# The offset convolution of a 7x7 deformable branch, over pairs of rows with a shared product

### What does this kernel compute?

```python
def deform_block(x, ow, ob, dw, pw, pb, K):
    pad = K // 2
    offsets = conv2d(x, ow, ob, pad)            # 128 -> 2*K*K channels, KxK taps
    out = deform_depthwise(x, offsets, dw, K, pad)
    return conv2d(out, pw, pb, 0)

c3, c5, c7 = jnp.split(x, 3, axis=1)
out3 = deform_block(c3, ..., 3)
out5 = deform_block(c5, ..., 5)
out7 = deform_block(c7, ..., 7)
out = jnp.concatenate([out3, out5, out7], axis=1)
return out * se_weight(out, fc1_w, fc2_w)
...
x = x + _L1_conv_ref(_gn(x), ...)
```

### Which lines change?

The 7x7 convolution of an image is computed for even rows y = 2i and odd rows y = 2i+1, 16 rows of each, so that a chain again fills 512 pixels. With x[r] the input rows and w[d] the rows of the weights, pairs of taps share products: the chain ODD multiplies the even input rows by w[2a] - w[2a+1] (a = 0 to 2) and by w[6] (28 taps), EVENS multiplies sums of neighbouring input rows by w[2a] (28 taps), ODDS sums of neighbouring rows by w[2a+1] (21 taps). Even output rows are EVENS - ODD, odd ones ODDS + ODD. This makes 77 taps of an image in place of 98. `hp` now holds, without padding columns, 33 rows of sums and the 16 even rows, made by `pad_sums`; `owd` holds the weight differences. ODD is copied to `odd7`, the two others are combined with it into alternate rows of `off`; both halves of an image are reduced and stored together after EVENS. Stage 0 now has ODD and ODDS of the first image (28 + 21 taps), stage 1 EVENS of it and the three chains of the second (28 + 77).

```diff
-CONV_UNITS = {0: [(2, 0)], 1: [(2, 1), (2, 2), (2, 3)], 2: [...]}
-CONV_FROM = {0: 4, 1: 0, 2: 90}
-CONV_TO = {0: 124, 1: 330, 2: 620}
+ODD, EVENS, ODDS = range(3)
+CONV_UNITS = {0: [(2, (ODD, 0)), (2, (ODDS, 0))], 1: [(2, (EVENS, 0)), (2, (ODD, 1)), (2, (ODDS, 1)), (2, (EVENS, 1))],
+              2: [(0, 0), (0, 1), (0, 2), (0, 3), (1, 0), (1, 1), (1, 2), (1, 3)]}
+CONV_BANKS = {0: [0, 1], 1: [0, 1, 0, 1], 2: [0, 1] * 4}
+CONV_FROM = {0: 2, 1: 0, 2: 90}
+CONV_TO = {0: 132, 1: 330, 2: 620}
+HALVES7 = KS[-1] // 2 + 1
+ROWS7 = H // 2
+SUMS7 = 2 * ROWS7 + 1
+HELD7 = SUMS7 + ROWS7
+def steps_of(gj, unit):
+    K = KS[gj]
+    if gj < 2:
+        return [divmod(tap, K) for tap in inner_first(K)]
+    kind, _ = unit
+    return [(a, dx) for a in (1, 0, 2, 3)[:HALVES7 - (kind == ODDS)] for dx in (3, 0, 1, 2, 4, 5, 6)]
+def rows7(kind, a):
+    last = ROWS7 + (kind == EVENS)
+    return max(0, 1 - a), min(ROWS7, last + 1 - a)
...
-        hp = a.sb("hp", [P, 2, PW, PW])
+        hp = a.sb("hp", [P, 2, HELD7, W])
+        owd = a.sb("owd", [P, HALVES7 - 1, KS[-1] * 2 * T7])
+        odd7 = a.sb("odd7", [M7, HALF])
...
             else:
-                last = e.matmul(bank_of(u[1])[0:M, :].rearrange("p (a b) -> p a b", b=W)[:, a0:z0, a1:z1], ow[:, (dy * K + dx) * M:(dy * K + dx + 1) * M],
-                                hp[:, s, r0 + a0:r0 + z0, c0 + a1:c0 + z1], start=(k == 0), stop=(k == K * K - 1))
+                (kind, s), a = unit, dy
+                a0, z0 = rows7(kind, a)
+                r0 = {EVENS: 0, ODDS: ROWS7 + 1, ODD: SUMS7}[kind] + a - 1
+                row = 2 * a + (kind == ODDS)
+                weights = owd[:, a, dx * M:(dx + 1) * M] if kind == ODD and a + 1 < HALVES7 else ow[:, (row * K + dx) * M:(row * K + dx + 1) * M]
+                last = e.matmul(bank_of(u[1])[0:M, :].rearrange("p (a b) -> p a b", b=W)[:, a0:z0, a1:z1], weights,
+                                hp[:, s, r0 + a0:r0 + z0, a1 + left:z1 + left], start=(k == 0), stop=(k == len(steps) - 1))
...
+        def take_odd(e, u):
+            filled(e, u)
+            e.tensor_copy(odd7[:], bank_of(u[1])[0:M7, :]).then_inc(s_cu[u[1]].sem, 1)
+            used(e, u)
+        def take_rows(e, kind, u, uses):
+            for r in range(2):
+                e.wait_ge(s_st[r].sem, s_st[r].at(uses * 16))
+            filled(e, u)
+            rows = off[:].rearrange("p r n -> p (r n)").rearrange("p (i o c) -> p i o c", o=2, c=W)[:, :, kind == ODDS, :]
+            e.scalar_tensor_tensor(rows, bank_of(u[1])[0:M7, :].rearrange("p (i c) -> p i c", c=W), ob[:, 2:3], odd7[:].rearrange("p (i c) -> p i c", c=W),
+                                   ALU.add, ALU.add if kind == ODDS else ALU.subtract).then_inc(s_cu[u[1]].sem, 1)
+            used(e, u)
+        def extremes(e, s):
+            for r in range(2):
+                for dst, red, neg in ((0, ALU.min, True), (1, ALU.max, False)):
+                    last = e.tensor_reduce(mx[:, dst, 2 * s + r:2 * s + r + 1], off[:, r, :], AX, red, negate=neg)
+                last.then_inc(s_red.sem, 1)
...
-        def pad(e, g, gns, loads):
-            e.wait_ge(s_x.sem, s_x.at(loads * 16))
-            tick(e)
+        def pad_sums(e):
+            rows = xin[:].rearrange("p s (i o c) -> p s i o c", o=2, c=W)
             for s in range(2):
-                norm_of(e, hp[:, s, RM:RM + H, RM:RM + W], xin[:, s, :].rearrange("p (a b) -> p a b", a=H), gns[g][s]).then_inc(s_hp.sem, 1)
+                e.tensor_copy(hp[:, s, SUMS7:HELD7, :], rows[:, s, :, 0, :])
+                e.tensor_tensor(hp[:, s, ROWS7 + 1:SUMS7, :], rows[:, s, :, 0, :], rows[:, s, :, 1, :], ALU.add)
+                e.tensor_tensor(hp[:, s, 1:ROWS7, :], rows[:, s, 0:ROWS7 - 1, 1, :], rows[:, s, 1:ROWS7, 0, :], ALU.add)
+                e.tensor_copy(hp[:, s, 0, :], rows[:, s, 0, 0, :])
+                e.tensor_copy(hp[:, s, ROWS7, :], rows[:, s, ROWS7 - 1, 1, :]).then_inc(s_hp.sem, 1)
...
-                e.wait_ge(s_ws.sem, s_ws.at(7))
+                rows = ow[:, 0:(K7 - 1) * K7 * M7].rearrange("p (a o m) -> p a o m", a=HALVES7 - 1, o=2)
+                e.tensor_tensor(owd[:], rows[:, :, 0, :], rows[:, :, 1, :], ALU.subtract).then_inc(s_ws.sem, 1)
+                e.wait_ge(s_ws.sem, s_ws.at(8))
...
-                            pad(e, 2, gns, 3)
+                            normalise_pair(e, 2, gns, 3, 8)
+                            pad_sums(e)
...
```

More of the change, by code:

```diff
@@ L1378 @@
 RING_AT = (0, 0, 1)
-CONV_UNITS = {0: [(2, 0)], 1: [(2, 1), (2, 2), (2, 3)], 2: [(0, 0), (0, 1), (0, 2), (0, 3), (1, 0), (1, 1), (1, 2), (1, 3)]}
-CONV_FROM = {0: 4, 1: 0, 2: 90}
-CONV_TO = {0: 124, 1: 330, 2: 620}
+ODD, EVENS, ODDS = range(3)
+CONV_UNITS = {0: [(2, (ODD, 0)), (2, (ODDS, 0))], 1: [(2, (EVENS, 0)), (2, (ODD, 1)), (2, (ODDS, 1)), (2, (EVENS, 1))],
+              2: [(0, 0), (0, 1), (0, 2), (0, 3), (1, 0), (1, 1), (1, 2), (1, 3)]}
+CONV_BANKS = {0: [0, 1], 1: [0, 1, 0, 1], 2: [0, 1] * 4}
+BLOCKS_BEFORE = (0, 0, 4)
+BLOCKS_OF = {0: [], 1: [(2, 0), (2, 1), (2, 2), (2, 3)], 2: CONV_UNITS[2]}
+CONV_FROM = {0: 2, 1: 0, 2: 90}
+CONV_TO = {0: 132, 1: 330, 2: 620}
 CONV_GAP = 56
@@ L1413, in __init__ @@
         self.items = KS[g] ** 2 * ITEMS1
-        self.bank = [0, 1] * 2 + ([1] * SE_UNITS + [0] if g == 0 else [c % 2 for c in range(len(own))])
+        self.bank = [0, 1] * 2 + ([1] * SE_UNITS if g == 0 else []) + CONV_BANKS[g]
         self.prior = []
@@ L1420, in __init__ @@
         self.conv0 = len(self.bank) - len(own)
-        order = [(c, k) for c, (gj, _) in enumerate(own) for k in range(KS[gj] ** 2)]
+        order = [(c, k) for c, of in enumerate(own) for k in range(len(steps_of(*of)))]
         rest = order[CONV_AHEAD[g]:]
@@ L1429, in __init__ @@
             self.at.setdefault(pos, []).append((c, k))
-            if k == KS[own[c][0]] ** 2 - 1:
+            if k == len(steps_of(*own[c])) - 1:
                 self.evac[pos + EVAC] = c
-        self.over = {k + 3: own[c][0] for k, c in self.evac.items() if own[c][1] == 3}
-        self.store = {min(k // ITEMS1 + 5, KS[g] ** 2): c for k, c in self.evac.items()}
-        assert len(self.evac) == len(self.store) == len(own)
+        ends = {k: own[c] for k, c in self.evac.items()}
+        self.over = {k + 3: gj for k, (gj, unit) in ends.items() if unit in (3, (EVENS, 1))}
+        self.store = {min(k // ITEMS1 + 5, KS[g] ** 2): [2 * unit[1], 2 * unit[1] + 1] if gj == 2 else [CONV_UNITS[g].index((gj, unit))]
+                      for k, (gj, unit) in ends.items() if gj < 2 or unit[0] == EVENS}
+        assert len(self.evac) == len(own) and sum(len(c) for c in self.store.values()) == len(BLOCKS_OF[g])
 P0 = Plan(0, FIRST_UNITS, (FIRST_UNITS // 2, FIRST_UNITS // 2))
@@ L1442 @@
 USES = [P2.used1[b] - P0.used0[b] for b in range(2)]
-CONVS_BEFORE = (0, 1, 4)
-CONVS_PAIR = 12
+BLOCKS_PAIR = 12
 NEAR = ROWB
@@ L1714, in layer1 @@
     M7 = 2 * T7
-    RM = KS[-1] // 2
+    K7 = KS[-1]
+    RM = K7 // 2
     PW = W + 2 * RM
@@ L1800, in conv_matmul @@
         def conv_matmul(e, gj, unit, k, u):
-            K = KS[gj]
+            K, steps = KS[gj], steps_of(gj, unit)
             M, far = 2 * K * K, RM - K // 2
[L1803 to L1807, removed]
+            dy, dx = steps[k]
+            left = dx - K // 2
+            a1, z1 = max(0, -left), min(W, W - left)
             if K in LO_ROW:
+                s, n = divmod(unit, 2)
+                up = dy - K // 2
+                a0, z0 = max(0, -up - 16 * n), min(16, H - up - 16 * n)
+                r0, c0 = n * 16 + dy + far, dx + far
                 M = stacked_cols(K)
@@ L1813, in conv_matmul @@
                     last = e.matmul(into, ows[:, at_w:at_w + M], hs[:, s, r0 + a0:r0 + z0, c0 + a1:c0 + z1, t],
-                                    start=(k == 0 and t == 0), stop=(k == K * K - 1 and t == 1))
+                                    start=(k == 0 and t == 0), stop=(k == len(steps) - 1 and t == 1))
             else:
-                last = e.matmul(bank_of(u[1])[0:M, :].rearrange("p (a b) -> p a b", b=W)[:, a0:z0, a1:z1], ow[:, (dy * K + dx) * M:(dy * K + dx + 1) * M],
-                                hp[:, s, r0 + a0:r0 + z0, c0 + a1:c0 + z1], start=(k == 0), stop=(k == K * K - 1))
-            if k == K * K - 1:
+                (kind, s), a = unit, dy
[5 more added lines that the diff above has]
+                                hp[:, s, r0 + a0:r0 + z0, a1 + left:z1 + left], start=(k == 0), stop=(k == len(steps) - 1))
+            if k == len(steps) - 1:
                 last.then_inc(s_pu.sem, 1)
@@ L1825, in take_offsets @@
             filled(e, u)
[L1826 to L1830, removed]
-                    tick(e)
-                e.scalar_tensor_tensor(off[0:M, r, :], bank_of(u[1])[lo:lo + M, :], 1.0 / LO_UP, off[0:M, r, :], ALU.mult, ALU.add).then_inc(s_cu[u[1]].sem, 1)
-            else:
-                e.tensor_scalar(off[0:M, r, :], bank_of(u[1])[0:M, :], ob[0:M, gj:gj + 1], None, ALU.add).then_inc(s_cu[u[1]].sem, 1)
```

(61 more changed lines are left out.)

### Where does the old version spend its time?

How to read it: one execution, slowest core, us unless ns; L and a number is a source line. 1 busy time by engine, 2 the same in 40 slices (tenths; PEclk the granted TensorE clock), 3 DMA queues, 4 the chain that set the end, 5 groups by cost and what they waited for, 6 DMA issues and landing times. The chain is left out here.

```text
span 6145.0 us, 119455 instructions
## 1 busy us (share of the span) xinstructions
PE 5578.4 (91%) x45628; PEld 3896.2 (63%) x45628; DVE 4809.9 (78%) x10108; ACT 3894.9 (63%) x5359; POOL 612.8 (10%) x772
## 2 busy tenths in 40 slices
PE   5999999999986998999989999899999996999798
PEld 2545454554543567886668875678756885655688
DVE  5988888888884889998889898898888996334333
ACT  3767777776770667886678876688856995211242
POOL 2111111111202101001011001110110000000000
PEclk9999999999998998999999999999999998999898
DMA  4222221221212655555455556455645564111798
GB/s 150 61 57 52 68 63 48 63 62 46 68 38 84 139 119 126 126 125 139 116 125 126 119 119 147 110 131 122 141 113 127 129 141 139 42 42 42 176 239 196
DMA packets 196238, 656.95 MB, mean 107 GB/s; under 512 B 62742, under 2 KB 64590, under 8 KB 152960
## 3 DMA queue, kind: packets, MB, share of 16 engines
q1 hardware_dynamic: 171312, 598.49, 39.7%
q0 software_dynamic: 24320, 50.37, 3.3%
HBM read 535.84 MB, written 62.15 MB: 97 GB/s over the span
## 5 line engine op out<-in xcount | busy, mean ns | idle before, releaser
L2439 PE MATMUL b_near_p<-b_near_work,b_near_hkt 64*128 64x144 f32 (+37 forms) x27520 | 2078.6, 305 | 181.1 <-DVE b_near_acc L2311 88.9
L2439 PEld LDWEIGHTS b_near_p<-b_near_work,b_near_hkt 64*128 64x128 f32 x27520 | 1937.7, 192 | 428.7 <-DVE b_near_work L2384 263.8
L2384 DVE TENSOR_TENSOR b_near_work<-b_near_work 128x140 f32<-128x140 f32 (+26 forms) x5312 | 1606.9, 357 | 167.4 <-PE b_near_p L2439 64.5
L2282 ACT ACTIVATE b_near_work<-b_near_work,b_near_mcol 128x512 f32<-128x512 f32 (+6 forms) x1328 | 765.3, 648 | 773.0 <-DVE b_near_work L2384 598.6
L2286 ACT ACTIVATE b_near_work<-b_near_work,b_near_mrow 128x544 f32<-128x544 f32 (+6 forms) x1328 | 762.6, 646 | 0.0
L539 ACT ACTIVATE a_ex<-a_p_t 128x1024 f32<-128x1024 f32 x512 | 523.7, 1023 | 363.6 <-PE a_p_t L477 362.5
L614 DVE TENSOR_REDUCE a_nm<-a_p_x 128x1 f16<-128x1024 f32 x512 | 626.1, 1223 | 148.2 <-PE a_p_x L466 141.4
L2311 DVE SCALAR_TENSOR_TENSOR b_near_acc<-b_near_p,b_near_dwc,b_near_acc 128x323 f32<-128x323 f32 (+14 forms) x1088 | 629.4, 581 | 116.9 <-PE b_near_p L2439 110.8
L1816 PE MATMUL b_near_p<-b_near_hp,b_near_ow 128*98 128x480 f32 (+14 forms) x1568 | 669.9, 568 | 0.0
L620 DVE TENSOR_TENSOR a_el<-a_ex,a_eh 128x1024 f16<-128x1024 f32 x512 | 622.8, 1216 | 7.9 <-ACT a_eh L544 6.9
L544 ACT CAST a_eh<-a_ex 128x1024 f16<-128x1024 f32 x512 | 535.4, 1046 | 50.9
(11 more groups left out here) (225 smaller groups left out, 5439.9 us busy)
## 6 DMA issues: line engine op xcount, KB each, us to landing
b_near_work<-sampling_positions_near SPq DMA_DIRECT2D x664, 512.0 KB, 6.5
d_win<-merged_kernels SPq DMA_DIRECT2D x192, 263.0 KB, 6.9
b_near_xin<-x SPq DMA_DIRECT2D x21, 1024.0 KB, 9.3
a_xr<-in_x SPq DMA_DIRECT2D x12, 1536.0 KB, 6.5
a_xh<-in_x SPq DMA_DIRECT2D x9, 1536.0 KB, 6.4
x<-a_xr SPq DMA_DIRECT2D x9, 1536.0 KB, 5.7
b_near_xr<-x SPq DMA_DIRECT2D x13, 1024.0 KB, 15.6
x<-b_near_xr SPq DMA_DIRECT2D x13, 1024.0 KB, 5.3
```

Source lines behind the costliest of these rows:

```text
L2282: last = e.activation(rx[:, u, xo[c]:xo[c + 1]].rearrange("p (a b) -> p a b", a=H), pp[:, b, 1, :].rearrange("p (a b) -> p a b", a=H)[:, : ...
L2384: e.tensor_tensor(S[:, k % NS, 0:(r1 - r0) * w].rearrange("p (a b) -> p a b", b=w), rx[:, u, xo[cc]:xo[cc + 1]].rearrange("p (a b) -> p a ...
L2439: last = e.matmul(G[:, a0 - top:z0 - top, c0 - left:c1 - left], hkt[64 * s:64 * s + 64, SIDE * cr + cc, :], S[64 * s:64 * s + 64, k % NS, ...
```

### What were the times without the change?

| | before |
|---|---|
| median of 3 runs | 6155.11 us |
| span of the profiled execution | 6145.0 us |
| PE busy | 5578.4 us (91%) |
| DVE busy | 4809.9 us (78%) |
| ACT busy | 3894.9 us (63%) |
| POOL busy | 612.8 us (10%) |
| 7x7 convolution matmuls (L1816) | 1568 instructions, 669.9 us busy, mean 568 ns |

### What did the forecast say?

TensorE was taken to limit the 5x5 stage until VectorE's 183 us became the floor. A gain of 100 us in four pairs, against an opening of 6 us, partly hidden, led to 6062 us, between 6030 and 6105.

### What happened to the run time?

The edit saved 1.5% of the run time.

The changed kernel takes 6062.45 us (median of 4 runs, 6054.87 to 6070.46) against 6157.8 us before (4 runs, 6153.82 to 6163.48): ratio 0.9852, interval 0.9838 to 0.9865. Its profiled execution spans 6059.5 us, 85.5 us less than that of before. The medians lie 95.3 us apart: the profiled execution of the kernel before, 6145.0 us, ran faster than all four of its timed ones here. What follows compares the two profiled executions, so it accounts for the 85.5 us.

The account below looks back on a forecast made before the run.

Parts of the forecast that it names:

- the gain per pair would be less than the taps' own time: 5x5 stage: 42 taps are 36 us per pair, but VectorE at 183 us as the floor leaves 25 us.
- The mis-sized term: 5x5 stage: window of 220 us falls to about 195 us, a gain of 25 us per pair, 100 us in all.
- GpSimd's sums stay hidden: Last taps of the 7x7 stage: normalising and sums add about 10 us more GpSimd work per pair, expected hidden.
- The opening: Before any sampling: normalising, row sums and weight differences on VectorE cost an estimated 6 us, partly hidden.
- The strongest way to slower: Late GpSimd sums, strided additions and late double store delay next stages over 25 us per pair: 6175 us.
- the main term: 5x5 stage: 42 fewer convolution taps per pair gain 25 us per pair, 100 us in all.

### Why the total was right, and two of its terms were not

**The main cause: 42 convolution taps less per pair in a stage that TensorE limited.** With the changed kernel's other parts kept and 42 taps of TensorE's work put back into the 5x5 stage of each pair, the kernel took 6144.52 us, against 6062.45 us for the change as it is (timed at another time) and 6151.84 us for the kernel before, timed beside it. So about 82 us of the gain are this one thing, and the traces say the same: the 5x5 stages became 81.9 us longer together, of the 88.5 us that they had lost. The taps put back are narrower than the mean tap (450 columns), so they give back a little less than was taken; whether that is all of the 6.6 us is not shown. The gain is 95.3 us by the medians of the first comparison and 89.4 us against the 6151.84.

**That the gain per pair would be less than the taps' own time: right, and shown.** The prediction took 36 us of taps per pair and expected 25 us of them, since VectorE's 181 of 220 us would become the floor. The 5x5 stage fell by 20.2 to 23.6 us per pair, 88.5 us in all where 100 were forecast. With 21 of the 42 taps put back the kernel rose by 22 us, with all 42 by 82 us: the first half climbs in TensorE's new slack, the second half is paid. In the second pair's stage TensorE's busy time goes 223.7, 236.1, 254.2 us with 0, 21 and 42 additional taps, VectorE's stays at 237.8 to 241.2, and the stage takes 253.9, 261.1, 275.4. The stage stands 16 to 21 us above the fuller engine in each case, the kernel before included (276.8 against 255.9); for a stage of this kernel an estimate is the larger sum and that distance.

**The mis-sized term: 88 in place of 100.** The forecast took 195 us for a window of 220, 12 us above VectorE's 183: this distance was a guess. Over the whole stage it is 16 us (253.9 against 237.8 us). Besides, TensorE's busy time fell by 32.2 us per stage (255.9 to 223.7) and not by the 36.3 us of 42 times 0.865. How the missing 2 to 5 us per pair divide between these two is not shown. The convolution's taps kept their price: 105 of them now take 90.1 us, 0.858 us each, by these groups of the changed kernel in the first 225 us of the stage:

```profile
L2512 PE MATMUL b_near_p<-b_near_work,b_near_hkt 64*128 64x196 f32 (+17 forms) x1442 | 114.6, 308 | 19.4 <-DVE b_near_acc L2375 18.0 <-DVE b_near_work L2457 1.2
...
L1853 PE MATMUL b_near_p<-b_near_hp,b_near_ow 128*98 128x480 f32 (+10 forms) x168 | 70.7, 562 | 0.0
...
L1853 PE MATMUL b_near_p<-b_near_hp,b_near_owd 128*98 128x480 f32 (+6 forms) x42 | 19.4, 606 | 0.0
```

The sampling matmuls between them cost a little more: the stage's 1600 are busy 131.7 us in place of 129.2, and with 21 and 42 taps put back 129.5 and 130.1 us. Why is not shown.

**The step that failed: GpSimd's sums stay hidden, since it has little to do there.** They were in time, but not free: the 7x7 stages of the first three pairs became 17.5 us longer together. The larger part is VectorE held up by GpSimd. In the changed kernel's 7x7 stage of the second pair, where GpSimd prepares the third, the additions stand so in the list of work in order of time (start, duration):

```profile
3485.63 0.61 POOL L1950 COPY b_near_hp<-b_near_xin 128x512 f32<-128x512 f32 x1
3486.20 1.27 POOL L1951 TENSOR_TENSOR b_near_hp<-b_near_xin 128x512 f32<-128x512 f32 x1
3486.39 2.75 DVE L2457 TENSOR_TENSOR b_near_work<-b_near_work 128x272 f32<-128x272 f32 x2
...
3487.43 1.41 POOL L1952 TENSOR_TENSOR b_near_hp<-b_near_xin 128x480 f32<-128x480 f32 x1
```

Two products of VectorE take 2.75 us beside two additions of GpSimd. The groups by form (count, busy us, mean ns) of the 10 us that hold the additions (first two lines) and of the 10 us from 3470 us on, ahead of them (last two):

```profile
L2457 DVE TENSOR_TENSOR b_near_work<-b_near_work 128x272 f32<-128x272 f32 x4 | 5.0, 1292 | 0.0
...
L2457 DVE TENSOR_TENSOR b_near_work<-b_near_work 128x224 f32<-128x224 f32 x2 | 1.8, 914 | 0.0
...
L2457 DVE TENSOR_TENSOR b_near_work<-b_near_work 128x272 f32<-128x272 f32 x6 | 2.4, 441 | 0.0
...
L2457 DVE TENSOR_TENSOR b_near_work<-b_near_work 128x224 f32<-128x224 f32 x4 | 1.4, 393 | 0.0
```

A product of 272 columns takes 1292 ns in place of 441. Beside the four additions four products take 1387, 1439, 840 and 1503 ns, 3.1 us more than the same four before. A fifth, of 224 columns, takes 1449 ns beside GpSimd's addition of the grid, which the sums have pushed back to this place; the same product took 381 ns before. So the stage slips by 4.2 us in each of the three pairs; with every addition of rows made twice it slipped by another 3.8 to 3.9 us per pair and the kernel took 6071.76 us. The Trainium skill says in "SBUF — State Buffer", section "Who interferes with whom", that a VectorE instruction with two SBUF inputs contends with a GpSimd instruction that reads SBUF; by that rule the trace agrees for the additions. For GpSimd's normalising, which reads SBUF as well, it agrees only in part: while one ran for 3.94 us (3481.63 to 3485.57 us), VectorE's products of 176 columns took 326 ns, as in the stretch without it (341 ns). Of the 117 products that ran beside such a normalising alone in the changed kernel, 12 took 0.56 to 0.84 us longer. One is this, at 3218.12 us; the same product of the last pair, with no normalising beside it, took 347 ns:

```profile
L2457 DVE TENSOR_TENSOR b_near_work<-b_near_work 128x180 f32<-128x180 f32 x1 | 1.2, 1177 | 0.0
```

The kernel before has 12 such products too, so they do not add to the 17.5 us.

The rest of the 17.5 us, 2 to 3 us in the first and the second pair, goes with the clock. About 135 us into this stage the granted clock falls to half (1.2 of 2.4 GHz) for 10 us in the kernel before and in the changed kernel's third pair, and for 17 us in the changed kernel's first two. From 130 us into the stage on, 30 us, changed kernel, first and third pair:

```profile
core 0: us, PE busy (x) PEld busy (x) DVE busy (x) ACT busy (x) POOL busy (x), PEclk, DMA share, GB/s
...
2468.70:2498.70 30.00, 25.68 (x252) 23.31 (x251) 27.18 (x61) 19.91 (x29) 5.12 (x3) 0.72 0.50 125
...
4038.50:4068.50 30.00, 25.48 (x298) 23.10 (x296) 29.23 (x64) 21.52 (x30) 5.24 (x3) 0.83 0.51 127
```

With TensorE busy for the same 25.5 us, 252 matmul instructions are done at a mean clock of 0.72 and 298 at 0.83. In the 130 us ahead of it TensorE was busy 120.3 and 121.0 us, at a granted clock of 0.98 and 0.97. The length of the dip changed between the variants as well (10 us in the first pair with 21 taps back, 17 us with 42). In the one profile of the kernel before all three dips last 10 us, so whether the change makes long ones more frequent is open. What decides the length was not tried.

**The step that was missing: the 3x3 stage.** It had 49 taps before and after, and no gain was priced; it became 17.3 us shorter in all. Putting its convolution back to the old places gave 4.0 us of them back and left the kernel at 6062.32 us. What moved out of it is the end of a half image: two reductions of 0.68 us, the grid's addition on GpSimd, and the store. The traces show where the rest lies in the second pair. Item by item (by the start of VectorE's products) and with the convolution at its old places, the stage is 1.2 us ahead of the kernel before up to item 134, 2.4 us from item 135 on and 3.0 us from item 139 to the end. The first step of these two is the reductions, the second a product of VectorE beside the grid's addition. The groups by form of 2880.1 to 2885.7 us before:

```profile
L1837 DVE TENSOR_REDUCE b_near_mx<-b_near_off 98x1 f32<-98x512 f32 x2 | 1.3, 680 | 0.0
...
L2384 DVE TENSOR_TENSOR b_near_work<-b_near_work 128x99 f32<-128x99 f32 x1 | 0.8, 843 | 0.0
```

and the same product in the changed kernel (2863.7 to 2866.4 us), which has neither the reductions nor the addition here:

```profile
L2457 DVE TENSOR_TENSOR b_near_work<-b_near_work 128x99 f32<-128x99 f32 x1 | 0.3, 255 | 0.0
```

So the change, which adds holds of VectorE by GpSimd in the 7x7 stage, takes one away here, 0.6 us per pair. The first 1.2 us are not explained, and none of this was tried alone.

The store has a visible effect too, but behind this stage. The order of the transfer queue at the end of the second pair's 3x3 stage, before:

```profile
2884.10 0.36 SPq L1851 DMA_DIRECT2D sampling_positions_near<-b_near_off  x1
2884.51 2.79 SPq L1855 DMA_DIRECT2D b_near_work<-sampling_positions_near  x4
```

and after:

```profile
2859.19 0.39 SPq L2082 DMA_DIRECT2D x<-b_near_xr  x1
2859.62 3.56 SPq L1912 DMA_DIRECT2D b_near_work<-sampling_positions_near  x4
```

Before, the reads of the 5x5 stage's first positions stood in the queue behind a store that waited for eviction, extremes and grid: they went out at 2884.51 us, 5.1 us ahead of the stage's start at 2889.6. After, nothing is stored here, and they go out at 2859.62, 10.5 us ahead of 2870.1. VectorE's wait at the head of the 5x5 stage falls from 6.7 us to 3.1 us. This lead does not last: with the convolution at its old places the second pair is 6.9 us ahead at the first product of the 5x5 stage and 2.9 us at the fourteenth, no more than the 3.0 us at the end of the 3x3 stage. One place where it goes is a VectorE instruction of 736 columns that meets GpSimd's clearing of `acc` only now, in the changed kernel:

```profile
2875.62 1.80 POOL L2315 MEMSET b_near_acc<- 128x2048 f32 x1 [76.96 <-PE b_near_p L2007]
...
2876.62 1.20 DVE L2364 TENSOR_SCALAR b_near_work<-b_near_work 128x736 f32<-128x736 f32 x1
```

Before it took 0.54 us, with no work of GpSimd beside it.

**The opening: right.** 6 us were estimated for normalising in place, the sums and the weight differences on VectorE, partly hidden. The first stage starts 5.2 us later, of which 1.3 us lie ahead of layer 1, so the opening costs 3.9 us. 3.5 us of them are copies and sums between the normalising and the next eviction (1982.07 to 1985.55 us). The differences of 2058 columns took 2.3 us, but VectorE waits 6.9 us and more for TensorE's convolutions behind them, so they stay hidden; in the changed kernel's groups by line of the opening:

```profile
L2179 DVE TENSOR_TENSOR b_near_owd<-b_near_ow 128x2058 f32<-128x2058 f32 x1 | 2.3, 2299 | 0.0
```

**The strongest way to slower: no.** It had the sums late and the double store in the way. The stage behind the sums became shorter and not longer, and of the late store nothing is seen at the head of the 7x7 stage: by item the second and the third pair keep their lead there within 0.3 us for the first 240 items.

The total came out within a microsecond of the forecast by luck: an unpriced loss (17 us, GpSimd and clock) met an unpriced gain of the same size (17 us, 3x3 stage), and the main term, too high by the traces (100 for 88.5), met a difference of the medians that is 10 us above that of the traces. The mechanism of the main term was right; the last two digits were luck.

### To carry to other kernels

Work taken from the limiting engine pays until the next engine's busy sum is reached, and the stage here stood 16 to 21 us above the fuller of the two: take both sums from the stage itself, and put work back in halves to see the bend. Work moved to an idle engine is free only if it doesn't hold up the busy one; here GpSimd's four two-input additions held four products of VectorE by 0.4 to 1.1 us each, and a handful of them per stage shows. When work moves from one stage to another, look also at what stood behind its end in an in-order queue, and follow the lead further than the first item: a store that leaves let the next stage's loads out 5 us earlier, and fourteen items on nothing of it was left.

### What was not expected of the hardware?

- VectorE's product of two SBUF tensors is held while GpSimd adds two SBUF tensors: 441 ns become 1292 ns beside additions of 1.27 to 1.45 us. VectorE's sum into `acc`, which reads PSUM, took its usual 1.27 to 1.28 us beside such additions. GpSimd's one-input normalising of about 4 us left most products alone and held 12 of 117, by 0.56 to 0.84 us; what tells these apart was not found.
- VectorE's instruction of 736 columns with one input took 0.54 us alone and 1.20 us beside GpSimd's memset of `acc`.
- TensorE's granted clock fell to half for 10 us in some executions of the same stretch and for 14 or 17 us in others; 17 in place of 10 us cost 2 to 3 us.
